# Ten own heads as five pairs of seven block products, with the gate heads placed between the pairs

## The diff under test

Heads 0 to 5 stay as they were, except that three convolution blocks instead of two ride along in a head (one in the sixth). Heads 6 to 15 become five pairs. For a pair, the products V, K and Q (2 heads x 2 halves of the tokens, inner dimension in two halves) are each formed by seven products of 8 matmuls instead of eight of 8. The right-hand sides need three sums of parts of the normed x (twelve VectorE operations of 128x1024 bf16, in heads 3 to 5) and two differences written in place (eight operations, after the last read by head 5); each product of a pair needs five VectorE operations of 128x1024 bf16 on the weights, three copies out of PSUM on ScalarE and six VectorE operations of 128x512 float32 to combine. Three gate heads (six groups) follow each pair, and one is left behind the last pair. The scratch lies in the buffer of x, so x is loaded a second time (2 x 4 MB) when Q's last product and the last attention rows are done, and ScalarE adds the bias to x between its evictions of Wo.

```
-GLAG = 8
-SILU_AT = {1: range(0, 4), 3: range(4, 8), 5: range(8, 12), 7: range(12, 16)}
+H1 = 6
+NHP = (NCH - H1) // 2
+GP = 3
+CONV_AT = {h: range(3 * h, min(3 * h + 3, NCH)) for h in range(H1)}
+FORM_AT = {3: (0, (0, 0), (4, 1)), 4: (1, (0, 0), (0, 1)), 5: (2, (4, 0), (4, 1))}
+SILU_AT = {1: range(0, 5), 3: range(5, 11), 5: range(11, 16)}
+
+ORD = [(1, 0), (0, 1), (1, 1), (0, 0)]
...
+        aforms = [xhid[:, n * 8 * SUB:(n + 1) * 8 * SUB] for n in range(3)]
+        asum = [xhid[:, (12 + n) * NTOK:(13 + n) * NTOK] for n in range(4)]
...
+        AB = [dict(a=0, c=1, d=2, b=3), dict(a=4, c=5, d=6, b=7), dict(a=0, c=1, d=2, b=3)]
+        GBANK = [7, 4, 6, 5]
+
+        def aforms_rhs(m, c):
+            if m in (1, 6, 7):
+                return aforms[[1, 6, 7].index(m)][:, c * SUB:(c + 1) * SUB]
+            return {2: lnk(c, 0), 3: lnk(c, 1), 4: lnk(8 + c, 0), 5: lnk(8 + c, 1)}[m]
...
-        for h in range(NCH):
+        for h in range(H1):
             LK[1, h] = ring_load(d_wk[h], "mk", 2 * h + 2)
             LV[1, h] = ring_load(d_wv[h], "mv", 2 * h + 2)
             LQ[h] = ring_load(d_wq[h], "mq", 2 * h + 2)
-            if h >= GLAG:
-                LG[h - GLAG] = ring_load(d_wg[h - GLAG], "mg", 2 * (h - GLAG) + 2)
-        for h in range(NCH - GLAG, NCH):
+        for j in range(NHP):
+            hh = (H1 + 2 * j, H1 + 2 * j + 1)
+            for L, src, done in ((LV, d_wv, "av"), (LK, d_wk, "ak"), (LQ, d_wq, "aq")):
+                for h in hh:
+                    L[h if L is LQ else (1, h)] = ring_load(src[h], done, 7 * (j + 1))
+            for h in range(GP * j, GP * j + GP):
+                LG[h] = ring_load(d_wg[h], "mg", 2 * h + 2)
+        for h in range(GP * NHP, NCH):
             LG[h] = ring_load(d_wg[h], "mg", 2 * h + 2)
...
-            for h in range(NCH):
+            for h in range(H1):
                 for s in range(2):
                     mgroup("k", h, s)
                     if h:
@@ -481,16 +512,107 @@
                     E.matmul(bank(6 + s), ones1[:, :], half(sk, s), start=True, stop=True).then_inc(S["mnk"], 1)
                 for s in range(2):
                     mgroup("q", h, s)
-                if h >= GLAG:
-                    if h == GLAG:
-                        E.wait_ge(S["csilu"], NCH)
-                    for s in range(2):
-                        mgroup("g", h - GLAG, s)
-            for h in range(NCH - GLAG, NCH):
...
+            def att_quad(j, t):
+                q = 3 * j + t
+                la, lb = att_loads(q)
+                A, Bw = wbuf(la), wbuf(lb)
+                s1, s2, s5 = [asum[(3 * q + i) % 4] for i in range(3)]
...
+                out = {1: "a", 2: "d", 3: "c", 4: "d", 5: "c", 6: "b", 7: "a"}
...
+                n0 = 2 * H1 + 4 * j
+                for n, m in enumerate(QUAD):
+                    if m == 1:
+                        E.wait_ge(S["aw"], 5 * q + 1)
+                        if t == 0:
+                            if j == 0:
+                                E.wait_ge(S["at"], 4)
+                            E.wait_ge(S["mkv"], n0)
+                            if j:
+                                E.wait_ge(S["mlnq"], n0)
+                                E.wait_ge(S["mqr"], n0)
+                        elif t == 1:
+                            E.wait_ge(S["mqr"], n0)
+                            E.wait_ge(S["mlnq"], n0)
+                            if j:
+                                E.wait_ge(S["mg1"], 2 * GP * j)
+                        else:
+                            E.wait_ge(S["avd"], 6 * j + 6)
+                    elif m == 2:
+                        E.wait_ge(S["aw"], 5 * q + 2)
+                    elif m == 3:
+                        wait_w(E, la)
+                        if q == 0:
+                            E.wait_ge(S["at"], 16)
+                    elif m == 6:
+                        E.wait_ge(S["aw"], 5 * q + 4)
+                    elif m == 4:
+                        wait_w(E, lb)
+                        E.wait_ge(copied, 3 * j + 2)
+                        if q == 0:
+                            E.wait_ge(S["at"], 20)
+                    elif m == 5:
+                        E.wait_ge(copied, 3 * j + 3)
+                    else:
+                        E.wait_ge(S["aw"], 5 * q + 5)
+                    for c in range(8):
+                        mm = E.matmul(bank(AB[t][out[m]]), lhs[m][:, c * 128:(c + 1) * 128], aforms_rhs(m, c),
+                                      start=(n < 4 and c == 0), stop=(c == 7), skip_group_check=True)
+                    mm.then_inc(done, 1)
+                    if j == 0 and t == 0 and m in (1, 2):
+                        qnorm(H1 - 1, m - 1)
+                    if t == 2 and m == 2:
+                        pair_knorm(j, 0)
+                        pair_knorm(j, 1)
+                    if t == 2 and m == 6:
+                        pair_knorm(j, 2)
+                        pair_knorm(j, 3)
...
+            def gate_group(h, s, j=None):
+                i = 2 * h + s
+                if s == 0:
+                    wait_w(E, LG[h])
+                if i == 0:
+                    E.wait_ge(S["csilu"], NCH)
+                if j is not None:
+                    E.wait_ge(S["mlnk"], 2 * H1 + 4 * j + i % 4 + 1)
+                if i >= 4:
+                    E.wait_ge(S["mg1"], i - 3)
+                group(GBANK[i % 4], wbuf(LG[h]), lambda c: tok(xcv, c, s)).then_inc(S["mg"], 1)
+
+            for j in range(NHP):
+                for t in range(3):
+                    att_quad(j, t)
+                for g in range(2 * GP):
+                    gate_group(GP * j + g // 2, g % 2, j)
+                    if g < 2:
+                        pair_qnorm(j, 2 * g)
+                        pair_qnorm(j, 2 * g + 1)
+            for h in range(GP * NHP, NCH):
                 for s in range(2):
-                    mgroup("g", h, s)
-                    if h == NCH - GLAG:
-                        qnorm(NCH - 1, s)
+                    gate_group(h, s)
 
...
+            def att_sums(q):
+                la, lb = att_loads(q)
+                wait_w(E, la)
+                wait_w(E, lb)
+                A, Bw = wbuf(la), wbuf(lb)
+                a11, a12, a21, a22 = A[:, 0:1024], A[:, 1024:2048], Bw[:, 0:1024], Bw[:, 1024:2048]
+                for i, (x, y) in enumerate([(a11, a22), (a21, a22), (a11, a12)]):
+                    n = 3 * q + i
+                    if n >= 4:
+                        p = (n - 4) // 3
+                        E.wait_ge(S[["av", "ak", "aq"][p % 3]], 7 * (p // 3) + SUM_USED[(n - 4) % 3])
+                    E.tensor_tensor(asum[n % 4], x, y, ALU.add).then_inc(S["aw"], 1)
+                E.wait_ge(S["aw"], 5 * q + 3)
+                E.tensor_tensor(a21, a21, a11, ALU.subtract).then_inc(S["aw"], 1)
+                E.tensor_tensor(a12, a12, a22, ALU.subtract).then_inc(S["aw"], 1)
+
...
+            def att_c22(j, t, out):
+                dn, done, cp = S[["avd", "akd", "aqd"][t]], S[["av", "ak", "aq"][t]], S[["avc", "akc", "aqc"][t]]
+                E.wait_ge(cp, 3 * j + 3)
+                E.tensor_tensor(AM3[t], AM3[t], AM2, ALU.subtract).then_inc(dn, 1)
+                E.wait_ge(dn, 6 * j + 1)
+                E.tensor_tensor(AM1[t], AM1[t], AM3[t], ALU.add).then_inc(dn, 1)
+                E.wait_ge(dn, 6 * j + 2)
+                E.wait_ge(done, 7 * j + 4)
+                E.tensor_tensor(out, bank(AB[t]["b"]), AM1[t], ALU.add).then_inc(dn, 1)
+
+            def att_c11(j, t, out, read):
+                dn, done = S[["avd", "akd", "aqd"][t]], S[["av", "ak", "aq"][t]]
+                E.wait_ge(done, 7 * j + 7)
+                E.tensor_tensor(AM3[t], bank(AB[t]["a"]), AM3[t], ALU.add).then_inc(dn, 1)
+                E.wait_ge(dn, 6 * j + 4)
+                E.wait_ge(*read)
+                E.tensor_tensor(AM3[t], bank(AB[t]["d"]), AM3[t], ALU.add).then_inc(dn, 1)
+                E.wait_ge(dn, 6 * j + 5)
+                E.tensor_tensor(out, AM3[t], bank(AB[t]["c"]), ALU.subtract).then_inc(dn, 1)
...
-            for h in range(NCH - GLAG, NCH):
+                if len(CONV_AT[h]) == 3:
+                    conv(CONV_AT[h][2])
+                if h in FORM_AT:
+                    m, x, y = FORM_AT[h]
+                    for p in range(4):
+                        att_form(two(aforms[m][:, p * NTOK:(p + 1) * NTOK]), p, lnpair(x[0] + p, x[1]),
+                                 lnpair(y[0] + p, y[1]), ALU.add)
+            att_sums(0)
+            E.wait_ge(S["mq"], 2 * H1)
+            E.wait_ge(S["cv"], 3 * NCH)
+            E.wait_ge(S["at"], 12)
+            for p in range(4):
+                att_form(lnpair(p, 1), p, lnpair(p, 1), lnpair(4 + p, 1), ALU.subtract)
+            for p in range(4):
+                att_form(lnpair(4 + p, 0), p, lnpair(4 + p, 0), lnpair(p, 0), ALU.subtract)
+            main_q(H1 - 1)
...
+            for j in range(NHP):
+                n0 = 2 * H1 + 4 * j
```

(244 more changed lines are left out.)

19 lines of the change are left out of this document (4 added, 15 removed).

## What the kernel has to compute

```
q = einsum('btc,dc->btd', x, Wq); k = einsum(..., Wk); v = einsum(..., Wv)      # 16 heads of 128
gate = sigmoid(einsum('btc,dc->btd', silu(conv(x)), gate_w) + gate_b)
q, k = l2norm(q), l2norm(k)
S_t = g * S_(t-1) + k_t * v_t          # a scan over the tokens, per head and channel
y = einsum('btc,dc->btd', gate * S * q, Wo)
x = x + layernorm(y); x = x + ffn(layernorm(x))
```

## Where the time went without the edit

| | us |
|---|---|
| times of three runs | 2173.03, 2260.78, 2147.74 (median 2173.03) |
| the profiled execution's time | 2148.57 |
| its span, slowest core | 2147.0 |
| TensorE busy | 2096.9 (98%) |
| VectorE busy | 1351.9 (63%) |
| ScalarE busy | 687.4 (32%) |
| chain of waits: share of TensorE, VectorE, DMA | 88%, 6%, 3% |

### One profiled run, no edit

How to read it: one execution, slowest core, us unless ns; L and a number is a source line. 1 busy time by engine, 2 the same in 40 slices (tenths; PEclk the granted TensorE clock), 3 DMA queues, 4 the chain that set the end, 5 groups by cost and what they waited for, 6 DMA issues and landing times.

```text
span 2147.0 us, 28783 instructions; the slowest of 8 cores (2140.1 to 2147.0 us)
## 1 busy us (share of the span) xinstructions
PE 2096.9 (98%) x9516; PEld 949.2 (44%) x9710; DVE 1351.9 (63%) x2139; ACT 687.4 (32%) x1080; POOL 180.5 (8%) x344
## 2 busy tenths in 40 slices
PE   6999999999999999999999999999999999999999
PEld 2444444444444444444444444444444444444444
DVE  4768866753332127742888898888888885444442
ACT  3355347664445535421233323223332200000000
POOL 2000000000000100111000000000000000000000
PEclk8999999999999999999999999999999999999999
DMA  9844444444444483779865655444444756555652
GB/s 152 223 65 74 77 72 76 73 74 74 75 73 78 84 133 53 121 133 148 190 130 91 147 89 90 88 79 84 92 80 79 160 108 138 111 114 117 118 117 60
DMA packets 61600, 222.18 MB, mean 103 GB/s; under 512 B 6416, under 2 KB 6544, under 8 KB 60432
## 3 DMA queue, kind: packets, MB, share of 16 engines
q0 software_dynamic: 48960, 178.28, 49.3%
q1 hardware_dynamic: 12496, 42.05, 5.8%
HBM read 377.59 MB, written 20.97 MB: 186 GB/s over the span
## 4 chain that ended last, share of the span: by engine, by line
PE 88%; DVE 6%; DMA 3%; issue 2%; ACT 1%; POOL 0%; DVEq 0%; ACTq 0%; POOLq 0%; another core or an unknown queue 0%
PE ps L344 39%; PE ps L651 25%; PE ps L664 20%; DMA wring<-w 2%; DMA xcv<-wv 1%; PE ps L602 1%; DVE rc L743 1%; PE ps L463 0%; PE ps L481 0%; DVE lnx L987 0%; DVE xcv L746 0%; PE ps L386 0%; PE ps L528 0%; PE ps L525 0%; DVE rc L908 0%
## 5 line engine op out<-in xcount | busy, mean ns | idle before, releaser
L344 PE MATMUL ps<-lnx,wring 128*128 128x512 bf16 x1505 | 340.0, 379 | 1.3
L344 PE MATMUL ps<-xcv,wring 128*128 128x512 bf16 x1130 | 252.4, 379 | 2.0 <-DVE xcv L746 0.7
L344 PEld LDWEIGHTS ps<-lnx,wring 128*128 128x128 bf16 x1536 | 150.3, 98 | 181.2
L344 PE MATMUL ps<-att,wring 128*128 128x512 bf16 x1003 | 227.2, 379 | 1.2
L664 PE MATMUL ps<-x_sb,wring 128*128 128x512 bf16 x942 | 216.0, 379 | 1.0
L651 PE MATMUL ps<-xcv,wring 128*128 128x512 bf16 x847 | 202.5, 379 | 3.7 <-ACT sc L1395 2.7
L1438 POOL DMA_DIRECT2D wring<-w x208 | 110.2, 532 | 1141.4 <-PE ps L651 585.7
L651 PE MATMUL ps<-lnx,wring 128*128 128x512 bf16 x847 | 202.6, 379 | 0.9
L651 PE MATMUL ps<-xcv,lnx 128*128 128x512 bf16 x846 | 202.3, 379 | 0.9
L344 PEld LDWEIGHTS ps<-xcv,wring 128*128 128x128 bf16 x1152 | 112.1, 98 | 136.7 <-issue 2.1
L344 PEld LDWEIGHTS ps<-att,wring 128*128 128x128 bf16 x1024 | 100.1, 98 | 120.8 <-issue 0.2
(11 more groups left out here) (204 smaller groups left out, 2501.6 us busy)
## 6 DMA issues: line engine op xcount, KB each, us to landing
wring<-w POOLq DMA_DIRECT2D x208, 512.0 KB, 6.8
wring<-wk POOLq DMA_DIRECT2D x28, 512.0 KB, 6.3
wring<-wv POOLq DMA_DIRECT2D x28, 512.0 KB, 6.3
x_sb<-x SPq DMA_DIRECT2D x2, 4096.0 KB, 25.9
wring<-wq POOLq DMA_DIRECT2D x16, 512.0 KB, 6.2
wring<-wg POOLq DMA_DIRECT2D x16, 512.0 KB, 6.2
wring<-wo POOLq DMA_DIRECT2D x16, 512.0 KB, 6.9
res<-x_sb SPq DMA_DIRECT2D x8, 1024.0 KB, 31.8
```

The costliest lines, as they stand in the source:

```text
L344: mm = E.matmul(bank(bk), wv[:, c * 128:(c + 1) * 128], rhs(c), start=(c == 0), stop=(c == NCH - 1), skip_group_check=True)
```

## Measured

Change in run time: +1.8%.

| | before | after |
|---|---|---|
| times of single runs, us | 2147.74, 2150.45, 2173.03 | 2189.99, 2191.47, 2192.26 |
| ratio after to before | | 1.0184, 95% interval 1.013 to 1.0238 |
| span of the profiled execution, us | 2147.0 | 2190.5 |
| TensorE busy, us | 2096.9 (98%) | 2090.4 (95%) |
| VectorE busy, us | 1351.9 | 1468.4 |

The change made the kernel slower by 1.84%, some 40 us; the interval lies wholly above 1, and leaves open whether it is more than 2%. One slower run of each kernel, 2260.78 and 2373.02 us (in the latter the cores of one die showed a granted clock of 0.90), is left out, as such runs are in the experiments. The 3% of "another core or an unknown queue" in the chain are for the most part the 57 us in which ScalarE waits for x. The first view is the page's TensorE clock and DMA share in 40 slices of 54.8 us.

The account below looks back on a forecast made before the run. The prediction took TensorE to bound the kernel where the change acts. From 2148 us it took 26 for removed matmuls and added 6 (seam), 3 (pairs) and 6 (x at Wo): 2137 us, between 2117 and 2172.

Parts of the forecast that it names:

- the term for x at Wo: At Wo: ScalarE waits for the second x between two evictions, so TensorE stops when its four banks are full; 6 us added.
- The strongest way to end slower: Pairs and Wo: VectorE falls behind 5 us in every pair, x lands 25 us late; with the seam, 2178 us.
- Removed matmuls: In the five pairs: V, K and Q each take 56 matmuls instead of 64; 120 fewer, 25.9 us saved.
- The seam between the sixth head and the first pair: Before the first pair's third product: TensorE waits for VectorE's last convolution and form, weight sums and differences; 6 us added.
- The pairs, estimated at 3 us: In the five pairs: next V's weights arrive only after Q's end, their sums ahead of two scans; 3 us on all five.
- VectorE's lateness: At the seam: VectorE, given a third convolution in each of the first five heads, arrives late; estimated at 6 us.

## Looking back

### Why the prediction was wrong

**The main cause.** The prediction gave 2137 us, and the kernel took about 2190 us. What made it slower is the second load of x. Its later half landed 89 us after it was asked for; ScalarE, which does its work in order, stood 57.2 us at the first operation on x, between two evictions of Wo, the output projection; and TensorE, its four banks full, stopped for 46.4 us. Four runs show it from four sides. Without the second load the kernel took 2144.6 us. With the load kept and ScalarE's operations on x moved behind the first half of Wo it took 2154.7 us. With six Wo loads held until x had landed the stop shrank to 26.8 us and the ratio to the kernel before to 1.0129. And the second load put alone into the kernel before, with none of the seven products, made that 2196.8 us.

**The step that failed: the term for x at Wo, 6 us.** It named the right mechanism, ScalarE waiting for x between two evictions until TensorE's banks are full, and missed its size: 46.4 us, and 5 us more in the 22 us behind it. The 6 us were not worked out from the figures that stood beside them. One of these was also misread: the 25.9 us that x was to take by itself are the median of two landings, and x was complete after 32.3 us. Above all, the work of the queues was not added up. The kernel before showed these two rows, the first for 690 to 830 us, the second for the whole span:

```profile
q0 software_dynamic: 3372, 12.24, 52.5%
```

```profile
q1 hardware_dynamic: 12496, 42.05, 5.8%
```

The weights' queue alone kept the sixteen DMA engines busy for 52.5% of 140 us, 74 us; the queue that also carries x moved 42.05 MB in 5.8% of 2147 us, 3.0 us for each MB, so 8.4 MB of x cost 25 us. Those 99 us of DMA work have to be done in a stretch in which the engines are already at 0.91, while ScalarE wants x 19 us into Wo. After the change the engines were busy to the full from 720 to 800 us, and the second half of x landed at 803 us, together with the last of six Wo loads that had been asked for after it.

The Trainium skill, on the page "DMA: Bandwidth & Descriptors", section "Queues, rings and completion order", says that each DMA engine takes turns between the queues that have work, one packet at a time. The trace agrees as far as it goes: between 690 and 830 us x had 21.0% of the engines' time and the weights 50.0%, and holding six weight loads back brought x 19.5 us forward. How the turns fell was not measured.

**The strongest way to end slower** that the prediction named had x land 25 us late at Wo and VectorE behind by 5 us in every pair, 2178 us. Its part on x was the right one, and too small; in the pairs the whole loss was 6.5 us, not 25.

**Removed matmuls: right, and mostly lost again.** With 120 matmuls fewer, the stretch is worth 25.9 us at 0.216 us each. But the kernel showed 20.7 us of it lost again before Wo begins, against 9 us in the forecast (6 at the seam, 3 in the pairs):

- Heads 0 to 5, for which the sum had no term: 29 weight loads fewer in 136 us, 6.3 us. In the fifth head TensorE waits 3.4 us for ScalarE, where six SiLU operations and a table load stand ahead of a norm.
- The seam between the sixth head and the first pair, estimated at 6 us: 37 weight loads fewer, 8.0 us. 6.0 us are a wait for VectorE's weight sums; the rest is the clock.
- The pairs, estimated at 3 us: 30 weight loads fewer in 287 us, 6.5 us. Most of it stands ahead of the matmuls for the norms of q (line 591), which wait for ScalarE's norms: 4.1 us in five waits by the matmul records, and by the weight loads, which idle there six times (us in total, times, longest),

```profile
PEld ps L591 <- issue: 6.7, 6, 1.3
```

Put together, 2147 - 25.9 + 20.7 + 46.4 + 5 makes 2193 us, close to the span of 2190.5 us.

VectorE's lateness was forecast and is real, but it is only the first of two bounds at the seam. With the second load left out and the right-hand sides not formed either, the wait for VectorE fell to 1.1 us and the kernel took 2143.1 us, only 1.5 us less than without the second load alone, because a wait of 4.1 us for ScalarE took its place. With ScalarE's SiLU operations gone as well both waits went and the kernel took 2129.65 us, 0.9917 of the kernel before. About 18 us is therefore what the seven products gain where nothing crowds them before the pairs, in a kernel that leaves out the residual, the right-hand sides and the SiLU. The pairs lost 7 us there too, and no run took their waits for the norms away.

**The clock.** A wait can cost twice. At the seam the granted clock is 0.60 in the 7 us from 417 us on, near the lower of its two levels (1.2 GHz), behind a wait of 6.0 us, and the weight loads start 0.43 us apart instead of 0.216:

```profile
417.00:424.00 7.00, 6.20 (x18) 2.34 (x19) 6.90 (x12) 4.16 (x5) 0.00 (x0) 0.60 0.00 0
```

```profile
418.18 0.15 PEld L560 LDWEIGHTS ps<-x_sb 128*128 128x128 bf16 x1 [0.27 <-issue]
418.61 0.15 PEld L560 LDWEIGHTS ps<-x_sb 128*128 128x128 bf16 x1 [0.28 <-issue]
```

TensorE starts again at 417.8 us. The 6.2 us from there to 424 us hold 29 weight loads at full clock, and 19 started: about 2 us on top of the wait. The Trainium skill, "TensorE: Matmul & The Clock Gate", Part 1, tells of the same two levels and of start-to-start times of 426.7 and 215.7 ns for this width; these rows agree. The prediction had no term for it.

It is no fixed price, though. These are the 7 us around the end of the wait of 3.4 us in the fifth head, first in the changed kernel, then in the run with the operations on x moved, which had the same wait; and behind them that run's wait at the seam:

```profile
377.00:384.00 7.00, 6.40 (x22) 2.68 (x23) 4.76 (x7) 6.52 (x11) 0.34 (x1) 0.76 0.00 0
```

```profile
377.00:384.00 7.00, 6.26 (x29) 2.99 (x31) 4.68 (x7) 6.72 (x11) 0.53 (x1) 1.00 0.12 10
```

```profile
PE ps L560 <- DVE x_sb L991: 7.7, 1, 7.7
```

With the clock at 1.00 in the fifth head the wait at the seam was 7.7 us instead of 6.0: TensorE came earlier and waited longer for VectorE. The 1.7 us that the lower clock took ahead of the seam came back there.

### What to carry to other kernels

Scratch that overwrites a resident tensor is paid with a reload, and the reload's price is not its landing time elsewhere: add up the DMA work of every queue in the stretch where it runs, and compare the sum with the moment of the first use. Keep an operation that waits for a DMA out of the in-order stream of the engine that empties another engine's buffers. Where matmuls are taken out of a stage that TensorE bounds, look at every engine's longest run of work between two operations that TensorE needs: once the first bound is lifted, the next one can stand right behind it, as it did here.

### What was not expected of the hardware

- TensorE ran at the lower clock behind a wait of 6.0 us (0.60 in 7 us) and, in the changed kernel, behind one of 3.4 us (0.76); in another run the same 3.4 us were followed by the full clock.
- The two halves of x, 4 MB each, landed after 19.6 and 32.3 us the first time, and after 32.3 and 89.1 us beside Wo's weight loads, although over the 140 us x's queue had only 21.0% of the engines' time and theirs 50.0%.
- A table load took 1.28 us on ScalarE each way, so five SiLU operations of 1.06 us kept it from everything else for 7.9 us (412.69 to 420.60 us, in the run without the right-hand sides).
